# Fused four-layer block on eight cores: the up weights pass tiles 0 and 1 block by block, the small products of the condition are spread, and the work ahead of the attention loop is reordered

**Trace summary.** One profiled execution on the slowest core, in us unless ns is written; L12 is line 12 of the kernel. 1 busy time (PEld: TensorE's weight loads), 2 busy tenths in 40 slices (PEclk: granted clock), 3 DMA queues, 4 the chain that ended last, 5 costly groups with the idle time before them and its releaser, 6 DMA issues.

```text
span 222.8 us, 3950 instructions; the slowest of 8 cores (218.3 to 222.8 us)
## 1 busy us (share of the span) xinstructions
PE 199.0 (89%) x1551; PEld 145.3 (65%) x1551; DVE 135.7 (61%) x266; ACT 106.6 (48%) x216; POOL 56.2 (25%) x59
## 2 busy tenths in 40 slices
PE   6929999999999999997998886988989899989990
PEld 6727785776666776875886564855545454569990
DVE  2247668175749392699386996688979001155544
ACT  2056522152331423339575655478776999432210
POOL 1002000001300130571142540039999500010003
PEclk9976996999999999999999997599999999999999
DMA  5999999997756998000000494000000000000001
GB/s 58 186 258 254 322 332 290 303 282 272 262 205 235 315 300 310 0 0 0 3 0 1 85 364 167 0 0 3 1 3 0 3 0 3 0 0 3 0 0 47
DMA packets 7109, 27.11 MB, mean 122 GB/s; under 512 B 946, under 2 KB 2164, under 8 KB 4788
## 3 DMA queue, kind: packets, MB, share of 16 engines
q1 hardware_dynamic: 7092, 26.88, 39.5%
HBM read 26.61 MB, written 0.26 MB: 121 GB/s over the span
## 4 chain that ended last, share of the span: by engine, by line
PE 66%; DVE 17%; ACT 6%; DMA 5%; issue 2%; POOL 1%; SPq 1%; POOLq 0%; DVEq 0%
PE PS L1044 19%; PE PS L987 8%; DVE NM L911 7%; PE PS L1064 6%; PE PS L1287 6%; PE PS L1460 5%; DMA RAW<-in_upT 5%; PE PS L1216 5%; PE PS L1416 3%; PE PS L1085 3%; ACT PT L654 3%; PE PS L1181 3%; PE PS L1075 1%; PE PS L1240 1%; DVE st L821 1%
## 5 line engine op out<-in xcount | busy, mean ns | idle before, releaser
L911 DVE TENSOR_REDUCE NM<-PS 128x1 f32<-128x512 f32 (+1 forms) x64 | 40.5, 683 | 7.7 <-PE PS L1216 7.2
L654 ACT ACTIVATE PT<-PS 128x512 f32<-128x512 f32 x64 | 33.4, 651 | 4.3 <-PE PS L1287 4.1
L547 ACT ACTIVATE HID<-PS,st 128x512 f32<-128x512 f32 x16 | 11.0, 687 | 33.3 <-PE PS L1044 29.1
L1044 PE MATMUL PS<-upH,HH 128*128 128x512 f32 x64 | 22.3, 432 | 4.5 <-ACT upH L539 4.5
L815 DVE SCALAR_TENSOR_TENSOR HID<-PS,st,HID 128x512 f32<-128x512 f32 x16 | 11.9, 747 | 19.6 <-PE PS L1044 19.6
L371 POOL TENSOR_SCALAR st<-st 128x4 f32<-128x4 f32 (+2 forms) x8 | 1.5, 192 | 87.9 <-ACT junk L464 31.6
L1044 PE MATMUL PS<-upH,HL 128*128 128x512 f32 x64 | 20.8, 407 | 0.0
L1044 PE MATMUL PS<-upL,HH 128*128 128x512 f32 x64 | 20.7, 405 | 0.0
L1216 PE MATMUL PS<-KS,QS 64*128 64x256 f32 (+1 forms) x96 | 16.4, 396 | 4.2 <-DVE NM L911 3.4
L1287 PE MATMUL PS<-PT,VS 128*32 128x256 f32 x256 | 18.4, 387 | 1.6 <-ACT PT L654 1.1
L1044 PEld LDWEIGHTS PS<-upH,HH 128*128 128x128 f32 x64 | 11.7, 201 | 9.0 <-issue 6.9
(11 more groups left out here) (205 smaller groups left out, 409.1 us busy)
## 6 DMA issues: line engine op xcount, KB each, us to landing
ring<-in_genT SPq DMA_DIRECT2D x16, 1024.0 KB, 7.6
RAW<-in_upT SPq DMA_DIRECT2D x4, 512.0 KB, 12.2
ghRaw<-in_ghT SPq DMA_DIRECT2D x4, 512.0 KB, 9.1
X<-in_x SPq DMA_DIRECT2D x2, 512.0 KB, 14.2
downRaw<-in_downT SPq DMA_DIRECT2D x1, 1024.0 KB, 15.8
ooRaw<-in_outT SPq DMA_DIRECT2D x1, 1024.0 KB, 11.7
qkvRaw<-in_qkvT SPq DMA_DIRECT2D x1, 768.0 KB, 9.5
smallSB<-in_smallW SPq DMA_DIRECT2D x1, 448.0 KB, 15.9
```

Source lines behind the costliest of these rows:

```text
L547: nc.scalar.activation(HID[:, t % 2, half * W:(half + 1) * W], PS[:, (2 * u) % 3, :], ACT.Gelu, scale=rs0[:, t:t + 1]).then_inc(gelu_made, 1)
L654: nc.scalar.activation(PT[:, e % PTS, :], PS[:, exp_bank(e), :], ACT.Exp, scale=0.25).then_inc(exp_made, 1)
L911: nc.vector.tensor_reduce(dst, src, AX.X, ALU.max, negate=True).then_inc(s1_read[bank], 1)
L1044: mm = nc.tensor.matmul(PS[:, n % 3, :], (HH, HL)[a][c][:, k, cols], (upH, upL)[b_][:, k, w:w + W], start=(a, b_, k) == (0, 0, 0), stop=(b ...
```

**Starting point.**

| | us |
|---|---|
| median of 3 runs | 223.95 (223.26 to 225.63) |
| profiled execution, its own time | 224.83 |
| span of its slowest core (core 0) | 222.8 |
| spans of the eight cores | 218.3 to 222.8 |
| TensorE busy in the span | 199.0 (89%) |
| VectorE busy | 135.7 (61%) |
| ScalarE busy | 106.6 (48%) |
| GpSimd busy | 56.2 (25%) |

**Reference program.**

```python
# L0: conditioned norm, GELU-gated up projection, quantised down projection
h = x * ((cond @ norm_w.T + 1.0) * rsqrt(mean(x * x) + 1e-6))
val, gate = split(h @ up_w.T)                    # up_w: 2048 x 256
h = val * gelu(gate)
x = act_quant(h) @ weight_quant(down_w).T + x    # int8-like rows, ternary weights
# L1: adapter whose weights are generated from the condition
Wd_b = Wd + 0.1 * (cond @ Wdd.T + bdd)           # Wdd: 32768 x 64, and so Wdu
Wu_b = Wu + 0.1 * (cond @ Wdu.T + bdu)
x = x + relu(x @ Wd_b.T + bd) @ Wu_b.T + bu
# L2: ada-rmsnorm, attention with 16 heads of 16, residual by alpha(cond); then SwiGLU
q, k, v = split_heads(ada(x) @ Wq.T), ...
x = x + a_alpha * (softmax(0.25 * q @ k.T) @ v @ Wo.T)
x = x + f_alpha * (silu(ada2(x) @ gate.T) * (ada2(x) @ hidden.T) @ out_w.T + out_b)
# L3: layernorm with a shift from the condition
out = (layernorm(x) * w + b + tanh(cond @ lin_w.T + lin_b)) * w + b
# x: 2 x 1024 x 256, float32
```

**Patch.** The first transfers are smaller: x comes in parts of 2, 2 and 4 tiles instead of 4 and 4, and the first block of up weights in two halves (one per k), each split by ScalarE and VectorE as it lands. Tiles 0 and 1 pass the up weights block by block: the order is half 0 of tile 0, half 0 of tile 1, half 1 of tile 0, half 1 of tile 1, in place of tile after tile. The transposes of x for tiles 2 and 3 move between them. Warm-up matmuls stand behind the first transposes and behind the wait for the first up weights. The condition's columns are computed two at a time behind tiles 2 and 3, and its five rows one at a time in tiles 4 and 5. The first generated piece moves from tile 1 to the end of tile 2, and the pieces per slot change so that 5 pieces instead of 3 stand behind tile 6's first half. Down products and residual sums come one slot later. Ahead of the attention loop the query transposes of pairs 0 and 1 come behind the maxima of pair 3, and the last `turn` transposes alternate with the last units of maxima, two by two.

```diff
-GEN_AT = ((0, 0), (1, 1), (1, 1), (1, 1), (1, 2), (2, 2))
+GEN_AT = ((0, 0), (0, 0), (0, 1), (1, 1), (1, 2), (2, 3))
+TILE_HALVES = ((0, 0), (1, 0), (0, 1), (1, 1)) + tuple((t, half) for t in range(2, 8) for half in range(2))
...
-WARM = (4, 8)
+WARM = (4, 6, 7, 3)
...
+XT_SPLITS = 3
+VEC_TILE = 3
+ROW_BANKS = (5, 3, 5, 3, 5)
...
-    front += [turned(0), maxima(3, 0, 0) + maxima(3, 0, 1), maxima(2, 1) + maxima(2, 2),
-              maxima(3, 1) + maxima(3, 2)]
+    front += [maxima(3, 0, 0), maxima(3, 0, 1), turned(0, 1) + turned(1, 1), maxima(2, 1),
+              maxima(2, 2) + maxima(3, 1), maxima(3, 2)]
...
-            def load_x(c):
-                sp.dma_start(X[:, 4 * c:4 * c + 4, :], x[:, 4 * c:4 * c + 4, :]).then_inc(ld_x[c], 16)
+            def load_x(part):
+                first, last = ((0, 2), (2, 4), (4, 8))[part]
+                sp.dma_start(X[:, first:last, :], x[:, first:last, :]).then_inc(ld_x[part], 16)
...
-            for s in range(4):
-                sp.dma_start(RAW[:, s, :, :], upT[:, :, UPCOL[s]:UPCOL[s] + W]).then_inc(ld_up[s], 16)
+            for k in range(KD):
+                sp.dma_start(RAW[:, 0, k, :], upT[:, k, UPCOL[0]:UPCOL[0] + W]).then_inc(ld_up[k], 16)
+            for s in range(1, 4):
+                sp.dma_start(RAW[:, s, :, :], upT[:, :, UPCOL[s]:UPCOL[s] + W]).then_inc(ld_up[s + 1], 16)
+                if s == 1:
+                    load_x(1)
             sp.dma_start(downRaw[:, :, :], downT).then_inc(ld_down, 16)
             sp.dma_start(smallSB[:, D:], smallW[:, D:]).then_inc(ld_small, 16)
             for n, t_ in enumerate((bu, outb)):
                 sp.dma_start(ROWS[0:1, D * n:D * n + D], t_).then_inc(ld_brow, 16)
             for d in range(2 * PIECES):
                 load_gen(d)
-                if d == 2:
-                    load_x(1)
+                if d == 0:
+                    load_x(2)
...
+            def x_high(part):
+                act.wait_ge(xt_mm, part + 1)
+                nc.scalar.activation(HH[0][:, 1, OWN * part:OWN * part + OWN], PS[:, XT_BANKS[0][1], OWN * part:OWN * part + OWN],
+                                     ACT.Copy, scale=VEC[:, 1:2]).then_inc(hh_made, 1)
...
+            def row_copy(n):
+                act.wait_ge(bc_mm, n + 1)
+                nc.scalar.activation((alphaA, alphaF, l3add, buB, outbB)[n][:, :],
+                                     PS[:, ROW_BANKS[n], 0:D], ACT.Copy).then_inc(bc_read, 1)
...
+            x_high(0)
+            mean_squares(0)
             up_halves(0)
             up_halves(1)
-            mean_squares(0)
+            gelu(0, 0)
             up_halves(2)
             up_halves(3)
-            for t in range(6):
+            gelu(1, 0)
+            x_high(1)
+            mean_squares(1)
+            gelu(0, 1)
+            gelu(1, 1)
+            act.wait_ge(ld_down, 16)
+            nc.scalar.activation(dwn[:, :, :], downRaw[:, :, :], ACT.Abs, accum_out=dsum).then_inc(dsum_made, 1)
+            for t in range(2, 6):
                 gelu(t, 0)
-                if t == 1:
-                    act.wait_ge(bc_mm, 1)
-                    for t_, bank, half in ((alphaA, 6, 0), (alphaF, 6, 1), (l3add, 7, 0), (buB, 7, 1), (outbB, 4, 1)):
-                        nc.scalar.activation(t_[:, :], PS[:, bank, D * half:D * half + D], ACT.Copy).then_inc(bc_read, 1)
+                if t == 2:
+                    turned_quantised(0)
+                if t == 4:
+                    row_copy(0)
+                if t == 5:
+                    row_copy(3)
+                    row_copy(4)
                 gelu(t, 1)
-                if t == 0:
-                    act.wait_ge(ld_down, 16)
-                    nc.scalar.activation(dwn[:, :, :], downRaw[:, :, :], ACT.Abs, accum_out=dsum).then_inc(dsum_made, 1)
+                if t == 4:
+                    row_copy(1)
+                    row_copy(2)
                 if t == 5:
...
-            for us in front[:6]:
+            for us in front[:7]:
                 units(us)
-            for n in range(11, len(TURNS)):
+            turned(11)
+            turned(12)
+            units(front[7])
+            for n in range(13, len(TURNS)):
                 turned(n)
-            for us in front[6:]:
+            for us in front[8:]:
...
+            def up_low(s):
                 c = UPCOL[s]
-                dve.wait_ge(up_high, s + 1)
+                if s == 0:
+                    for k in range(KD):
+                        dve.wait_ge(up_high, k + 1)
+                        nc.vector.tensor_tensor(upL[:, k, c:c + W], RAW[:, s, k, :], upH[:, k, c:c + W],
+                                                ALU.subtract).then_inc(up_split, 1)
+                    return
...
+            split_xt(0)
+            up_low(0)
+            up_low(1)
+            hidden(0, 0)
+            up_low(2)
+            up_low(3)
+            split_xt(1)
+            hidden(1, 0)
+            hidden(0, 1)
+            quantise(0)
+            hidden(1, 1)
+            quantise(1)
+            for t in range(2, 6):
...
+            def turn_x(part):
+
+                pe.wait_ge(ld_x[part], 16)
+                if part == 0:
                     pe.wait_ge(consts_made, 1)
+                if part == 1:
+                    pe.wait_ge(xt_split, 1)
+                if part == 2:
+                    pe.wait_ge(dsum_read, 1)
+                    pe.wait_ge(vec_ready, 1)
+                tiles = 4 if part == 2 else 2
+                for k in range(KD):
+                    for i in range(tiles):
+                        bank, col = (XT_BANKS[1][k], P * i) if part == 2 else (XT_BANKS[0][k], OWN * part + P * i)
+                        mm = nc.tensor.transpose(PS[:, bank, col:col + P],
+                                                 X[:, 2 * part + i, P * k:P * k + P], identF[:, :])
+                    if part == 2 or k == 1:
+                        mm.then_inc(xt_mm, 1)
...
+            def condition_row(n):
+
+                if n == 0:
+                    pe.wait_ge(condB_made, 1)
+                    pe.wait_ge(xt_split, XT_SPLITS)
+                if n == 3:
+                    pe.wait_ge(ld_brow, 32)
+                if n >= 2:
+                    pe.wait_ge(bc_read, n - 1)
+                if n < 3:
+                    stationary, moving = condB[:, :], smallSB[:, 10 * P + D * n:10 * P + D * n + D]
                 else:
-                    pe.wait_ge(down_ready, 1)
-                    pe.wait_ge(bc_read, 5)
-                    pe.wait_ge(vec_ready, 1)
-                for k in range(KD):
-                    for i in range(4):
-                        mm = nc.tensor.transpose(PS[:, XT_BANKS[c][k], P * i:P * i + P],
-                                                 X[:, 4 * c + i, P * k:P * k + P], identF[:, :])
-                    mm.then_inc(xt_mm, 1)
-
-            def condition_rows():
-
-                pe.wait_ge(ld_brow, 32)
-                for n, bank in enumerate((7, 4)):
-                    nc.tensor.matmul(PS[:, bank, D:2 * D], ones[0:1, :], ROWS[0:1, D * n:D * n + D], start=True, stop=True)
-                pe.wait_ge(condB_made, 1)
-                pe.wait_ge(ld_small, 16)
-                for n in range(3):
-                    mm = nc.tensor.matmul(PS[:, 6 + n // 2, D * (n % 2):D * (n % 2) + D], condB[:, :],
-                                          smallSB[:, 10 * P + D * n:10 * P + D * n + D], start=True, stop=True)
-                mm.then_inc(bc_mm, 1)
+                    stationary, moving = ones[0:1, :], ROWS[0:1, D * (n - 3):D * (n - 3) + D]
+                nc.tensor.matmul(PS[:, ROW_BANKS[n], 0:D], stationary, moving,
+                                 start=True, stop=True).then_inc(bc_mm, 1)
...
-                    if t == 0:
-                        pe.wait_ge(up_high, 2 * half + vg + 1)
+                    n = 2 * TILE_HALVES.index((t, half)) + vg
+                    if t == 0 and n > 0:
+                        pe.wait_ge(up_high, 2 * half + vg + 2)
                     if n >= 3:
                         pe.wait_ge(gelu_made if vg else hid_made, (n - 3) // 2 + 1)
                     w = UPCOL[2 * half + vg]
                     for a, b_ in ((0, 0), (1, 0), (0, 1)):
-                        if t == 0 and b_:
-                            pe.wait_ge(up_split, 2 * half + vg + 1)
+                        if t == 0 and b_ and n > 0:
+                            pe.wait_ge(up_split, 2 * half + vg + 2)
                         for k in range(KD):
+                            if n == 0 and a == 0:
+                                pe.wait_ge((up_high, up_split)[b_], k + 1)
...
-            for t in range(6):
+            warm_up(WARM[2])
+            pe.wait_ge(ld_up[0], 16)
+            warm_up(WARM[3])
+            up(0, 0)
+            up(1, 0)
+            turn_x(1)
+            up(0, 1)
+            up(1, 1)
+            for t in range(2, 6):
                 up(t, 0)
-                if t != 1:
```

(135 more changed lines are left out.)

68 lines of the change are left out of this document (35 added, 33 removed).

**Forecast.** TensorE was taken as the bound up to the attention loop; -2.5 (start) - 2 (middle) - 2.5 (ahead of the loop) + 1.5 (late pieces) = -5.5 us, so 218.5 us, 8 times in 10 between 215 and 223.

**Outcome.** New time over old: 1.0421, so slower.

| | before | after |
|---|---|---|
| median, us | 224.79 (223.26 to 225.85, 4 runs) | 234.31 (232.82 to 241.27, 4 runs) |
| ratio to before | 1 | 1.0421, 95% interval 1.0359 to 1.0483 |
| profiled execution, its own time, us | 224.83 | 233.68 |
| span of its slowest core, us | 222.8 (core 0) | 231.9 (core 2) |
| spans of the eight cores, us | 218.3 to 222.8, mean 220.5 | 221.9 to 231.9, mean 226.8 |

The account below looks back on a forecast made before the run.

Parts of the forecast that it names:

- The ring: Behind tile 6's first half: generated pieces come later, the last late by about 1.5 us; counted as +1.5 us.
- the smaller operations around tiles 0 and 1: More, smaller ScalarE and VectorE operations around tiles 0 and 1 were said to cost little; no size given.
- strongest case against itself: Ring starves TensorE at delayed pieces, some 5 us; VectorE's maxima still bound the pre-loop stage; only start's gain left: 226.5 us.
- The start: First up products: smaller transfers bring the first product 2 us earlier, warm-ups give 0.5 us; term -2.5 us.
- The middle: Behind tile 1: spreading the condition products keeps the clock up for pieces, transposes, down and row products; -2 us.
- Ahead of the loop: Before the attention loop: alternating transposes with VectorE's maxima returns TensorE idle time and clock; -2.5 us.

**Why the prediction was wrong.**

The forecast was 5.5 us less; 4.2% more was measured, some 9.5 us. The main cause, outright: the new order makes TensorE wait in two places of its first 100 us where before it did not. One is for the ring of generated pieces (1.6 to 6.2 us a core, mean 4.1), the other for VectorE's hidden values of tile 2 (2.67 us on every core); behind each, seven of the eight cores ran at the low clock for a while. With two more pieces used in tile 3 and two fewer behind tile 6's first half, the time fell from 1.042 of the kernel before to 1.010 (interval 0.981 to 1.040); with the ternary weights made later, from 1.042 to 1.019 (1.011 to 1.027); with both, to 0.978 (0.972 to 0.984).

A mark helps to place the loss: the first matmul of the adapter's up step, right behind tile 6. It starts at 90.1 us before and at 98.4 us after, on the mean of the cores in one profiled execution each.

**The ring, a term that was mis-sized.** The forecast had it: a 1 MB piece can be loaded only when the one four before it is used, and the last would be 1.5 us late. It counted from the last pieces alone. The loss begins 40 us earlier. The first piece is used as before (about 31.7 us on core 4 in both), but by the end of tile 3 only three are used where before it was six, so the fifth, which had been used at 49.80 us on that core, came at 58.90:

```profile
49.80 1.07 PE L1064 MATMUL PS<-ring,cond 128*32 128x256 f32 x16
```
```profile
58.90 1.93 PE L1146 MATMUL PS<-ring,cond 128*32 128x256 f32 x32
```

(The second row, of the changed kernel, is two pieces in one.) Each unused piece keeps a buffer full and the queue idle: on core 3 the DMA share between 38 and 50 us fell from 0.85 (285 GB/s) to 0.30 (114 GB/s). That is some 2 MB not loaded (171 GB/s times 12 us). They are missing at the other end, when the pieces come five in a row: there the share is 0.97 or more on every core between 80 and 90 us, and on six cores TensorE is idle for 2.0 to 3.5 of those 10 us. So in place of 1.5 us the waits alone were 4.1 us on the mean, and the low clock came on top: on core 2 the last piece took 1.94 us for 1.07 and the up products behind it 4.8 for 3.0, another 2.7 us. Taking two pieces sooner moved the mark from 98.4 to 91.1 us, and from 94.3 to 88.1 us where the ternary weights were already made later: the ring was worth 6 to 7 us. The rule of the Trainium skill, page DMA: Bandwidth & Descriptors, section Rules for kernel authors, is to issue a DMA early and to wait for it late. Here the issue of a piece hangs on the use of another, and the trace agrees with the rule from its other side: later uses made later issues, and the waits had a mean of 4.1 us.

**VectorE in tile 2, a step that was missing.** The forecast wrote that the smaller operations around tiles 0 and 1 cost little and never asked what VectorE has to make in which order. The sum of the down weights moved from behind tile 1 to behind tile 2 on TensorE, while on VectorE the ternary weights that need it stayed ahead of tile 2's hidden values. VectorE, in its own order, waits 2.02 us for the sum on core 2, works 3.7 us, and only then frees the bank that TensorE needs for tile 3. The Trainium skill, page PSUM — Partial Sum Buffer, section Engine vs sequencer instructions, calls VectorE's queue strict FIFO; the trace agrees, with the hidden values at 40.75 us though their products had ended by 36.3. Making the ternary weights behind tile 2's hidden values removed the 2.67 us wait on every core, brought the mark from 98.4 to 94.3 us (and from 91.1 to 88.1 where the pieces were already used sooner), and left the ring's waits at 4.1.

The forecast's own strongest case against itself, 226.5 us, was the ring with some 5 us of waits. It had the mechanism and the lower clock right and the waits about right (4.1 us on the mean, 6.2 on one core), but was given little weight; the wait for VectorE stood in neither account.

**The start, right in sign, smaller and uneven.** 2.5 us were forecast for smaller first transfers and for the clock. The first up product starts 1.7 us earlier on the mean of the cores (13.4 to 11.7). Passing the weights block by block is worth another 1.5 to 1.9 us on the mean in the repaired kernel (both edits made): with tile after tile put back it was 0.993 of before instead of 0.978. But the transfers behind the first ones still land when they land. On core 0 of the changed kernel only 98 GB/s arrived between 8 and 15 us against about 300 on cores 3 and 6, its last up block was converted at 25.5 us against 16.3 to 18.3 on six cores (22.2 on core 2), and TensorE waited 7.0 us: 3.35 us for a block, and 3.66 us for hidden values that stand behind the last block's conversion in ScalarE's queue. The slowest core counts, and the spans of the cores lie 10.0 us apart where it was 4.5. That is no chance of one execution: in three of the four executions of the changed kernel they lie 9.5 to 10.5 us apart and 15.5 in the fourth, in 26 others of the kernel before 2.8 to 8.5. The start alone does not make it either: with the start unchanged and only the ternary weights later it is 3.9 to 8.6 us. How much of it the new order of transfers carries stays open.

**The middle, right only once the two waits are gone.** 2 us were to come from keeping the clock up where the condition's small products had stood in a row. The forecast read there that the piece behind them takes 1.94 us instead of 1.07; on core 0 the piece right behind them (at 33.57 us) took 1.07, and it was the next, behind transposes, that took 1.94. The products are spread now, but in the changed kernel the clock falls all the same, behind the 2.67 us wait at tile 3: on core 2 it is 0.86 from 38 to 50 us. In the repaired kernel the gain shows. Core 2 from 30 to 42 us, before and repaired (busy PE, PEld, DVE, ACT, POOL; clock, DMA share, GB/s):

```profile
30.00:42.00 12.00, 12.00 (x81) 8.64 (x81) 8.43 (x14) 3.54 (x8) 0.52 (x1) 0.72 0.87 244
```
```profile
30.00:42.00 12.00, 12.00 (x87) 9.32 (x85) 10.63 (x19) 5.54 (x13) 2.08 (x2) 1.00 0.67 253
```

The clock of this stretch is 0.72 to 1.00 before (mean 0.84) and 1.00 on all eight cores in the repaired kernel; 0.16 of 12 us is an estimate of 1.9 us. The mark comes 2.0 us earlier than before there. The start and this term are both in those 2.0 us, less what else the order costs; that rest was not taken apart.

**Ahead of the loop, right.** 2.5 us were forecast from alternating transposes with maxima. From the mark to the end the kernel takes 128.4 instead of 130.4 us on the mean of the cores. About half of that is the clock: before, on the five cores where it fell between 130 and 160 us (0.58 from 136 to 142 us on core 0) that part took 130.7 to 131.5 us, on the three others 129.0 to 129.1; after, 127.8 to 128.2 on six cores and 129.3 on two, where the clock is 0.83 and 0.72 from 154 to 160 us. So cores whose clock never fell gain 1.1 us too.

So, with the two new waits gone, the terms for the middle and for the loop come out about as forecast, and the kernel is 2.2% faster than before (1.3% by the medians of all runs). That this is near the 2.4% forecast for the whole is luck: the forecast held 1.5 us of ring waits that this kernel no longer has. What failed was the account of what the reorder makes late.

**What to carry to other kernels.**

Where a buffer ring is refilled by its uses, the schedule of uses is the schedule of transfers: before moving a use later, count what the queue can load in the stretch that follows, and what must then come at the end. When work is moved on one engine, walk down the queue of every other engine and look what now stands behind a wait for it; a long operation with no hurry belongs behind the short one that frees a bank. A change whose parts pull both ways is taken apart by two small edits, and their sum can be checked against both at once.

**What the runs showed that was not expected.**

- Two repairs that concern different waits add up: the mark behind tile 6 comes 7.3 us sooner with the pieces used sooner, 4.1 with the ternary weights later, 10.3 with both. (In the time it is 3.2 and 2.4 points singly and 6.4 together; the interval of the first, three points to either side, is too wide to make more of it.) The waits for the ring kept their mean of 4.1 us when the wait ahead of them was taken out, so neither hid the other.
- A piece of other work can be a cover: with a piece taken out of each of two tiles in the kernel before, TensorE waited 1.1 us in each for ScalarE's copy of 1.02 us, which had lain under it.
- A wait of 2.67 to 3.2 us can cost more than itself: behind it, on core 2, the pair of up products took 1.19 and 1.22 us instead of 0.62 for several microseconds, the lower of the two levels (1.2 for 2.4 GHz). It need not: on core 1 the same 2.67 us ahead of tile 3 were followed by pairs of 0.70 and 0.63 us, while behind its last wait for the ring, of only 1.52 us, the pair took 1.22.
